# Gates and first expert layer as row halves from high and low tiles, with new load and issue orders

## The edit

- A pair of gates is three fp32r products, high times high, low times high and high times low; each is two matmuls of 64 rows by 128 columns, one per row half, into two banks. The tiles `h1s` are gone, `h1_hi` and `h1_lo` are double buffered.
- The first expert layer is made in the same way from `w_l1_hi`, `w_l1_lo`, `xn2_hi` and `xn2_lo`.
- The loads of the first rows come first on SP; the convolution weights move to ACT's queue. Pair 2 has a home of its own and is loaded early. The split of the rows stands ahead of the tables of the recurrence on VectorE, and some of these tables move into iteration 1.
- Every engine but SP has one issue order for the first six iterations, one for the middle and one for the last seven.

```diff
-                def gate_product(k):
-                    if k == 0:
-                        after(pe, h1s_ready, a, 2)
-                    o = free_bank(it, q, k)
-                    if k < 8:
-                        mm(o, w_gate_hi[:, k, :], h1s[:, r, k % 2, :], True, False)
-                        ins = mm(o, w_gate_lo[:, k, :], h1s[:, r, k % 2, :], False, True)
...
+                def gate_pair(k):
+                    if valid(a):
+                        if k == 0:
+                            after(pe, h1lo_ready, a)
+                        o = free_pair(it, q, k)
+                        for n, (w, x) in enumerate(((w_gate_hi, h1_hi), (w_gate_lo, h1_hi), (w_gate_hi, h1_lo))):
+                            for par, rows in enumerate(halves):
+                                ins = mm(o[par], w[rows, k + par, :], x[rows, r, :], n == 0, n == 2)
+                                if n == 2:
+                                    ins.then_inc(s_done, 1)
...
                         o = free_pair(it, q, G_TILES.index(("l1", k)))
-                        quarters_next()
-                        for par, rows in enumerate(halves):
-                            for e in range(2):
-                                ws = slice(C * (k + e), C * (k + e) + C)
-                                ins = mm(o[par][halves[e], :], w_l1[rows, ws], xn2[rows, q, :])
-                            ins.then_inc(l1_done, 1)
+                        for n, (w, x) in enumerate(((w_l1_hi, xn2_hi), (w_l1_lo, xn2_hi), (w_l1_hi, xn2_lo))):
+                            for par, rows in enumerate(halves):
+                                ins = mm(o[par], w[rows, C * k:C * k + 2 * C], x[rows, q, :], n == 0, n == 2)
+                                if n == 2:
+                                    ins.then_inc(l1_done, 1)
...
# ScalarE: the convolution's output
-                        for par in range(2):
-                            nc.scalar.activation(h1s[halves[par], q, par, :], bank[B_FY][halves[par], 0:TOK], ACT.Relu,
-                                                 bias=b1col[halves[par], 0:1]).then_inc(h1hi_ready, 1)
+                        nc.scalar.activation(h1_hi[:, q, :], bank[B_FY][:, 0:TOK], ACT.Relu, bias=b1col[:, 0:1])\
+                            .then_inc(h1r_ready, 1)
                         nc.scalar.activation(h1[:, q, :], bank[B_FY][:, 0:TOK], ACT.Relu, bias=b1col[:, 0:1])\
                             .then_inc(h1_ready, 1)
-                def conv_out_high():
-                        nc.scalar.copy(h1_hi[:], h1[:, q, :]).then_inc(h1r_ready, 1)
...
# VectorE
-                def conv_out_low():
-                        for par in range(2):
-                            V.tensor_tensor(h1s[other[par], q, par, :], h1[halves[par], q, :],
-                                            h1s[halves[par], q, par, :].bitcast(F32), ALU.subtract).then_inc(h1s_ready, 1)
+                def second_low_part(s, buf):
+                        V.tensor_tensor(xn2_lo[:, buf, :].rearrange("p (g t) -> p g t", t=T),
+                                        bank[B_M][:, 0:TOK].rearrange("p (t g) -> p g t", t=T),
+                                        xn2_hi[:, buf, :].bitcast(F32).rearrange("p (g t) -> p g t", t=T), ALU.subtract)\
+                            .then_inc(xn_ready[1], 1)
+            def expert_split():
+                link(V.tensor_copy(w_l1_hi[:], w_l1[:]))
+                V.tensor_tensor(w_l1_lo[:], w_l1[:], w_l1_hi[:].bitcast(F32), ALU.subtract).then_inc(ffn_weights, 1)
...
# loads
+        def x_tiles(n, r):
+            if isinstance(n, int) and n == 2:
+                return xa_home, xb_home, xc_home
+            return xa[:, r], xb[:, r], xc[:, :, r]
...
+            load_x(0, 0)
+            sp.dma_start(b2raw[:], twice(d["L0_tok_b2"].rearrange("(c k) -> c k", k=TAPS))).then_inc(gate_in, 16)
...
+            load_x(2, 0)
```

More of the change, by code:

```diff
@@ L48, with filling, draining @@
 CONST_COLUMNS = 298
+def filling(it):
+    return isinstance(it, int) and it < FULL
+def draining(it):
+    return isinstance(it, int) and it >= PAIRS - 2
 def valid(step):
@@ L364, in load_x @@
                     return
-                if not (isinstance(s, int) and s < 2):
+                rows, outer, shifted = x_tiles(s, q)
+                early = isinstance(s, int) and s < 3
+                if not early:
                     after(sp, conv_done, s - 2)
-                    after(sp, gated_ready, s - 2, 9)
+                    after(sp, gated_ready, s - 2, 9, 6)
                 below = xz_view() if isinstance(s, int) and s == PAIRS - 1 else x_rows[0][s + 1]
@@ L371, in load_x @@
                 for half in range(2):
-                    sp.dma_start(xa[halves[half], q, :, 1:WW + 1], x_rows[half][s]).then_inc(x_in[q], 16)
-                    sp.dma_start(xb[halves[half], q, :, 0:WW - 1], (below, above)[half][:, :, 1:WW]).then_inc(x_in[q], 16)
+                    sp.dma_start(rows[halves[half], :, 1:WW + 1], x_rows[half][s]).then_inc(x_in[q], 16)
+                if not early:
+                    after(sp, gated_ready, s - 2, 9, 8)
                 for par, row in ((0, above), (1, below)):
-                    sp.dma_start(xc[0:64, par, q, :, 1:WW], row[:, :, 0:WW - 1]).then_inc(x_in[q], 16)
-                    sp.dma_start(xc[64:128, par, q], row).then_inc(x_in[q], 16)
+                    sp.dma_start(shifted[0:64, par, :, 1:WW], row[:, :, 0:WW - 1]).then_inc(x_in[q], 16)
+                    sp.dma_start(shifted[64:128, par], row).then_inc(x_in[q], 16)
+                if not early:
+                    after(sp, gated_ready, s - 2, 9)
+                for half in range(2):
+                    sp.dma_start(outer[halves[half], :, 0:WW - 1], (below, above)[half][:, :, 1:WW]).then_inc(x_in[q], 16)
             def xz_view():
@@ L390, in _ @@
             ld("ssm", d_raw[:, 1, :], d["L0_attn_D"])
[L392 to L405, removed]
-            load_x(1, 1)
+            load_x(1, 1)
+            for half, col, ki in ((0, 0, 1), (0, 1, 0), (1, 0, 2), (1, 1, 1)):
+                ld("mix", w_mixA[:, 0:6].rearrange("p (kj k) n -> p k kj n", k=2)[halves[half], col], w3v[:, ki])
+            for par, ki in ((0, 0), (1, 2)):
+                ld("mix", w_mixA[:, 6 + par], w3v[:, ki, 0:2].rearrange("c kj n -> kj c n"))
+                ld("mix", w_mixB[other[par], halves[par]], w3v[:, ki, 2])
             for k, n in enumerate(("b1", "m1", "be1", "b2", "m2", "be2", "g1", "g2", "v1", "v2")):
                 ld("ffn", praw[NQ * k:NQ * k + NQ, :], d[f"L0_ffn_{n}"].rearrange("(q e) h -> q (e h)", e=2))
+            sp.wait_ge(x_in[0], 128)
+            sp.wait_ge(pads_zeroed, FILLS)
+            load_x(2, 0)
             for hf in halves:
@@ L431, in body_io @@
                 s = it + 1
-                if not isinstance(s, int) or s >= 2:
+                if not isinstance(s, int) or s >= 3:
                     load_x(s, (q + 1) % 2)
@@ L544, in mix_weights_once @@
                         mix_weights()
[L546 to L554, removed]
+                if filling(it):
+                    first_power()
+                    last_gated_low()
+                    conv_out_low()
+                    mix_weights_once()
+                    biased_residual()
+                    second_power()
+                    chunk_sums()
+                    split_x(it + 1, (q + 1) % 2)
+                    output_states()
+                elif draining(it):
+                    mix_weights_once()
+                    conv_out_low()
+                    first_power()
+                    biased_residual()
+                    last_gated_low()
+                    second_power()
+                    chunk_sums()
+                    split_x(it + 1, (q + 1) % 2)
+                    output_states()
+                else:
+                    first_power()
+                    last_gated_low()
+                    biased_residual()
+                    second_power()
+                    conv_out_low()
+                    split_x(it + 1, (q + 1) % 2)
+                    chunk_sums()
+                    mix_weights_once()
+                    output_states()
             split_x(0, 0)
+            gate_low_weights()
             drive(pool, body, {2: batch_norms})
@@ L716, in body @@
-                hidden(2)
-                hidden(3)
-                spread_copies()
-                square(1, y, r)
-                hidden(4)
-                hidden(5)
-                normalised()
-                residual()
-                hidden(6)
-                hidden(7)
-                normalised_again()
-                split_outer(it + 1, r)
-            split_outer(0, 0)
-            drive(act, body, {4: lambda: act.wait_ge(factors_made, 1)})
+                if filling(it):
+                    tanh(0)
+                    tanh(1)
+                    tanh(2)
+                    tanh(3)
+                    softmax_exp()
+                    output_rows()
```

(245 more changed lines are left out.)

420 lines of the change are left out of this document (232 added, 188 removed).

## The computation

```python
t = _unfold3x3(x)                                   # 576 values per token
h1 = relu(einsum('bld,dc->blc', t, W1) + b1)
s = sigmoid(einsum('blc,cd->bld', h1, W2) + b2)     # the gates
h = einsum('bld,dc->blc', t * s, W3) + b3
h = h + recurrence(layernorm(h))                    # along the rows of tokens
x = layernorm(h)                                    # experts, weighted by a softmax
z = relu(bn(einsum('bfd,edh->bfeh', x, W1) + b1))   # the first expert layer
z = relu(bn(einsum('bfeh,ehk->bfek', z, W2) + b2))
h = h + einsum('bfed,fe->bfd', einsum('bfeh,ehd->bfed', z, Wo) + bo, w)
```

## Baseline

| | |
|---|---|
| time before, median of 3 | 889.7 us (886.8 to 889.79) |
| the profiled execution | 887.4 us |
| its span | 885.5 us |
| mean granted TensorE clock | 0.991 |
| PE busy | 826.1 us, 93% |
| PEld busy | 519.3 us, 59% |
| DVE busy | 755.2 us, 85% |
| ACT busy | 483.6 us, 55% |
| POOL busy | 425.4 us, 48% |
| chain of waits that ended last | PE 84%, DVE 6%, issue 4%, POOL 3% |
| PE busy from 200 to 700 us | 100% in each stretch of 100 us |
| DVE busy from 200 to 700 us | 88 to 90% |

### Its profile

One profiled execution on the slowest core, in us unless ns is written; L12 is line 12 of the kernel. 1 busy time (PEld: TensorE's weight loads), 2 busy tenths in 40 slices (PEclk: granted clock), 3 DMA queues, 4 the chain that ended last, 5 costly groups with the idle time before them and its releaser, 6 DMA issues.

```text
span 885.5 us, 20164 instructions
## 1 busy us (share of the span) xinstructions
PE 826.1 (93%) x6369; PEld 519.3 (59%) x6369; DVE 755.2 (85%) x1559; ACT 483.6 (55%) x921; POOL 425.4 (48%) x342
## 2 busy tenths in 40 slices
PE   0588799999999999999999999999999999999986
PEld 0455556665666566665666566656666566656542
DVE  5868798988899888988898889988898889888863
ACT  3354366555656565656655565656565665556332
POOL 2544545644555454644554455545464455443310
PEclk9999899999999999999999999999999999999999
DMA  4322222012211221022202221122102220200000
GB/s 91 77 42 43 41 43 53 12 43 53 51 22 29 51 51 36 15 51 51 51 6 45 51 51 23 29 51 51 36 15 51 51 51 10 51 5 11 13 11 21
DMA packets 131177, 34.22 MB, mean 39 GB/s; under 512 B 124318, under 2 KB 131014, under 8 KB 131142
## 3 DMA queue, kind: packets, MB, share of 16 engines
q1 hardware_dynamic: 130478, 33.32, 17.7%
q10 hardware_dynamic: 664, 0.45, 0.2%
HBM read 27.33 MB, written 6.42 MB: 38 GB/s over the span
## 4 chain that ended last, share of the span: by engine, by line
PE 84%; DVE 6%; issue 4%; POOL 3%; DMA 1%; ACT 1%; SPq 1%; DVEq 0%; POOLq 0%; ACTq 0%
PE bank L1153 76%; PE bank L1261 3%; PE bank L1269 3%; PE bank L1288 1%; POOL rstd L500 1%; DMA logs<-in_L_attn_gamma_log_dram 1%; PE bank L1320 1%; POOL rstd L506 1%; DMA xc<-in_x_dram 0%; DVE powers L781 0%; DVE h1s L1050 0%; DVE z L1061 0%; DVE gated L967 0%; POOL xb_lo L491 0%; DVE z L889 0%
## 5 line engine op out<-in xcount | busy, mean ns | idle before, releaser
L624 ACT ACTIVATE gate<-bank,b2col 128x448 f32<-128x448 f32 x252 | 149.8, 634 | 154.5 <-PE bank L1153 132.2
L686 ACT ACTIVATE z<-bank,c1col 128x448 f32<-128x448 f32 x224 | 126.6, 632 | 130.6 <-PE bank L1153 128.3
L1153 PE MATMUL bank<-z,w_l 64*64 64x448 f32 (+1 forms) x1344 | 192.1, 552 | 2.7 <-ACT z L686 1.6
L1061 DVE SCALAR_TENSOR_TENSOR z<-bank,nc2col,wbs 128x448 f32<-128x448 f32 x224 | 142.4, 679 | 10.0 <-PE bank L1153 5.6
L967 DVE SCALAR_TENSOR_TENSOR gated<-gate,xa 128x448 f32<-128x448 f32 x168 | 119.4, 753 | 0.1
L500 POOL TENSOR_TENSOR rstd<-varr,halfpow 112x8 f32<-112x8 f32 x28 | 82.8, 2957 | 65.2 <-DVE varr L942 65.2
L1153 PEld LDWEIGHTS bank<-z,w_l 64*64 64x64 f32 (+1 forms) x1344 | 58.2, 133 | 87.6 <-issue 64.1
L513 POOL TENSOR_TENSOR h2c<-h,csts 128x448 f32<-128x448 f32 x28 | 31.9, 1141 | 150.6 <-ACT csts L649 150.6
L1153 PE MATMUL bank<-xn,w_l 64*64 64x448 f32 x896 | 100.9, 543 | 0.1
L1153 PE MATMUL bank<-h1s,w_gate_hi 128*128 128x448 f32 x224 | 90.6, 404 | 2.7 <-ACT gate L624 2.6
L489 POOL TENSOR_TENSOR xa_lo<-xa,xa_hi 128x464 fp32r<-128x464 f32 x28 | 53.6, 1916 | 80.0 <-DVE xa_hi L1014 75.5
(11 more groups left out here) (223 smaller groups left out, 1673.7 us busy)
## 6 DMA issues: line engine op xcount, KB each, us to landing
xa<-in_x_dram SPq DMA_DIRECT2D x56, 112.0 KB, 3.0
out_dram<-ostage SPq DMA_DIRECT2D x56, 112.0 KB
xc<-in_x_dram SPq DMA_DIRECT2D x54, 112.0 KB, 2.8
xb<-in_x_dram SPq DMA_DIRECT2D x54, 110.0 KB, 2.9
xc<-in_x_dram SPq DMA_DIRECT2D x54, 110.0 KB, 2.9
w2raw<-in_L_tok_W_dram ACTq DMA_DIRECT2D x1, 288.0 KB
w_l<-in_L_ffn_W_dram SPq DMA_DIRECT2D x2, 128.0 KB
w_l<-in_L_ffn_Wo_dram SPq DMA_DIRECT2D x4, 64.0 KB
```

Source lines behind the costliest of these rows:

```text
L624: nc.scalar.activation(gate[:, k % 4, :], g, ACT.Tanh, bias=b2col[:, k:k + 1], scale=0.5)\
L686: nc.scalar.activation(z1[:, k, :], g, ACT.Relu, bias=c1col[:, k // 2:k // 2 + 1])\
L1061: V.scalar_tensor_tensor(z2[:, k, :].rearrange("p (b x) -> p b x", b=NB), g.rearrange("p (b x) -> p b x", b=NB), nc2col[:, k % 2, k // 2:k ...
L1153: return nc.tensor.matmul(dst, lhsT, rhs, start=start, stop=stop, skip_group_check=True)
```

## Forecast, written ahead of the run

TensorE was taken to bound the kernel from about 110 to 850 us. From 889.7 us, 39 us came off over 26 full iterations, 15 us at the start and 3 us at the end: 833 us, range 812 to 856 us.

## Timing with the edit

Change in run time: +3.4%.

The changed kernel takes 918.1 us, the median of 4 runs (914.8 to 919.9), against 888.6 us for the kernel before in the same runs: a ratio of 1.0337, interval 1.0309 to 1.0364. It is 29.5 us slower, where 57 us less were forecast (889.7 to 833 us).

What follows compares the result with a forecast made beforehand.

Steps and rivals of the forecast that it cites:

- 39 us were forecast as a gain there: Full iterations: 1.5 us less in each of 26, after bank waits, 39 us in all.
- the expected gain of the products: Gates and first expert layer: 0.21 us less for each of eight pairs of tiles, 1.7 us an iteration.
- If the new row halves run side by side, a pair is three steps of 0.20 us: Gates and first expert layer: a pair takes 0.61 us, against 0.82 us for a gate pair before.
- The 0.2 us an iteration set aside for waits for banks: Middle iterations: slower tanh and four banks make TensorE wait, so 1.5 of the 1.7 us is counted.
- The way to the other side that the prediction named: Row halves run serially: six steps, 1.23 us a pair, 3.2 us more an iteration, about 955 us; slower had 0.08.
- 1.7 us less an iteration: TensorE in gates and first expert layer: eight pairs of tiles, each 0.21 us less.
- VectorE is 1.4 us less busy, so it keeps step: VectorE, at 89%, loses two subtractions of 1.02 us and gains one of about 0.65 us, so TensorE still bounds.
- the new subtraction: VectorE, one added subtraction over 128x448 from PSUM, sized at about 0.65 us.
- The start gives 15 us: Start of the kernel: rows first, tables later and pair 2 in its own home save some 15 us.
- the 3 forecast: End of the kernel: its own issue order saves 3 us.

## Looking back

### Why the prediction was wrong

Most of the 85 us between the 833 us forecast and the 918.1 us measured lies in the middle iterations: 39 us were forecast as a gain there, and 35 us were lost. The main cause of the slower time is one wait of TensorE that the new middle order brought. In it, VectorE normalises the second layer norm while GpSimd makes three subtractions in a row, because the split of the next rows had been issued a little earlier. The normalisation, two inputs in SBUF, takes 1.98 us in place of 0.69 us, and TensorE stands 1.10 us longer ahead of the transposes that wait for it, in each middle iteration. Moving the one line that issues the split behind the normalisation brought the kernel from 918.1 to 893.9 us: 24.2 of the 29.5 us, 22.4 us of it in the middle iterations of the profiled executions. The Trainium skill (SBUF — State Buffer, Who interferes with whom) says that a VectorE instruction with two SBUF inputs contends with a GpSimd instruction that reads SBUF, and that the later one blocks until the first is through. The trace agrees that they contend: 1.98 us beside the subtractions, 0.72 us beside the last 0.17 us of one. But the normalisation did not end behind the subtraction that it met: it was held through the next one as well, which began 0.23 us after it, and ended 0.55 us behind that.

Without that wait the kernel is still no faster than before (893.9 us against 888.2 us), and that is the second thing to explain: where the expected gain of the products went.

- **"If the new row halves run side by side, a pair is three steps of 0.20 us": right.** Two matmuls of 64 rows start together, and the steps inside a block are 0.20 us apart. The 0.2 us an iteration set aside for waits for banks is not seen in these steps. The way to the other side that the prediction named, halves one after the other, did not come; the kernel got slower by another way.
- **"1.7 us less an iteration": wrong, this is the step that failed in size.** It took the price of a step in the middle of a row of them and multiplied. In the changed kernel the gates gave 0.70 us and the first layer 0.36 us (4.23 to 3.53, 3.39 to 3.03). A block of three steps is not three times 0.20 us: its first step takes about 0.3 us, with full rows too (0.29 us before), and with row halves the last takes 0.30 us in place of 0.21 us. The neighbours pay as well: the transposes between gates rose by 0.36, the second expert layer by 0.22, the convolution by 0.11 us, 0.69 us together.

  With the same number of steps, but over full rows, the gates and their neighbours took 0.78 us less (897.4 to 881.5 us, the first layer in f32 quarters of 64 x 64, as before, in both), and with the first layer so as well 1.21 us (896.5 to 868.2 us; these runs leave out half of the products, and with them half of the matmuls and weight loads, which is not told apart from the shape). That the shape counts is seen in the second layer, whose own matmuls never change: it took 0.22 us more beside a first layer of another shape, 64 x 128 or 128 x 128 alike.

  And even with full rows in the gates and quarters in the first layer, the shapes of before, an iteration took only 0.05 us less than before (28.73 against 28.78 us): the gates gave 0.59 us, the third layer and the logits took 0.45 us more and the transposes 0.10 us. The first layer's new form nets 0.13 us: with that layer alone put back to f32 quarters, in the old order, the iteration went from 29.38 to 29.51 us.

  The Trainium skill (TensorEngine Tiling (Array Packing), Key Properties) says that a change of tiling mode drains TensorE. The trace agrees as far as a block costs more next to another shape: here 0.09 us on leaving the gates, 0.11 us on entering the convolution and up to 0.27 us for a short block in between; that it is the draining which takes this time is not shown.
- **"VectorE is 1.4 us less busy, so it keeps step": near as a sum, wrong as a conclusion.** VectorE's busy time fell from 755.2 to 719.2 us and the new subtraction took 0.625 us, as sized. But what counts is where each instruction lies: one was slowed beside GpSimd, as told, and in the old order the new subtraction stands ahead of expert products that TensorE waits for (0.45 us an iteration; read from the trace, not shown by taking it away).
- **The middle order was not costed at all: the other step that failed, and the larger part of the slowdown.** It was taken as free, and with the old order put back in the middle the kernel took 896.5 us in place of 918.1 us. Beside the wait, the new middle order cost 0.55 us in the first eight mixing products, which it cuts in two, and 0.19 us at the states; it saved 0.32 us at the gates, 0.20 us at the turns and 0.31 us at the third layer and the logits. With the one line moved, the new order and the old one take the same time under the new products (29.35 and 29.38 us).
- **"The start gives 15 us": wrong.** The first convolution starts 7.7 us earlier (24.1 us), the fifth 3.4 us (107.4 for 110.8 us), the sixth 0.5 us. Between the first two, 18.4 us pass where it were 13.2 us: TensorE waits 2.44 us for weights from VectorE, and behind that wait, from 32 to 42.5 us, its granted clock is 0.55, nearer its lower level of 1.2 GHz than the upper of 2.4 GHz, with steps of 0.37 us up to 41.5 us; before, it was 1.00 from 32 to 45 us, and the steps of 0.37 us ended at 36 us. This differs between executions of the same start: with the one line moved in the middle, the granted clock in that stretch was 0.84, the first two convolutions were 16.4 us apart, and the sixth came 4.0 us earlier than before. What cost the rest by the sixth was not tried. The end gave 2.1 us of the 3 forecast.

### What to carry to other kernels

Price a matmul of another tile shape with its entry, its exit and its neighbours: short blocks of a new shape among others gave back most of what their steps saved here (1.06 us gained, 0.69 us lost at the neighbours). When orders change, lay VectorE's instructions with two SBUF inputs against GpSimd's, one by one, around every instruction that TensorE waits for: one line cost 22 to 24 us, while the busy share of every engine over the whole span had fallen. TensorE's busy share in the middle, 96% against 100% before, did not tell where; the distances of starts, block by block, did.

### What the runs showed that was not expected

Four transposes between gates take 0.35 us among full-row matmuls and 0.62 us among row halves: here a short block of one shape inside another costs nearly double. A second layer of 64 x 64 quarters costs 0.22 us more per iteration when the first layer between its blocks has another shape, be it 64 x 128 or 128 x 128 (3.49 us in both, 3.27 us with quarters). And the new order under the old loads took 1038.2 us: by its waits, one split that stands ahead of other work of VectorE, and waits 4.6 us an iteration for a load, holds the pipeline.
